# The attention outputs' turn kept in its own PSUM bank, with a new order of steps

**Trace summary.** One profiled execution on the slowest core, in us unless ns is written; L12 is line 12 of the kernel. 1 busy time (PEld: TensorE's weight loads), 2 busy tenths in 40 slices (PEclk: granted clock), 3 DMA queues, 4 the chain that ended last, 5 costly groups with the idle time before them and its releaser, 6 DMA issues.

```text
span 507.8 us, 8609 instructions
## 1 busy us (share of the span) xinstructions
PE 462.9 (91%) x3072; PEld 220.4 (43%) x3072; DVE 431.2 (85%) x812; ACT 265.4 (52%) x416; POOL 269.0 (53%) x229
## 2 busy tenths in 40 slices
PE   3998988999889999998899999999899899999986
PEld 2755444445344434454344444454434334433332
DVE  2735677798999999889979999979999999997894
ACT  1255553353676654346566654526775475357621
POOL 6311530364562558815645654814775759357962
PEclk9999997699999999999989999999999999999998
DMA  8800246926372521023067254121555135113100
GB/s 280 318 12 1 57 131 132 176 72 170 83 132 73 112 68 44 1 71 100 0 170 151 57 86 89 39 70 43 149 132 121 25 72 132 51 41 88 43 14 28
DMA packets 49889, 46.14 MB, mean 91 GB/s; under 512 B 6360, under 2 KB 39480, under 8 KB 49208
## 3 DMA queue, kind: packets, MB, share of 16 engines
q1 hardware_dynamic: 49848, 45.61, 35.8%
HBM read 37.47 MB, written 7.60 MB: 89 GB/s over the span
## 4 chain that ended last, share of the span: by engine, by line
PE 59%; DVE 27%; issue 5%; POOL 4%; ACT 2%; DMA 1%; SPq 1%; DVEq 0%; POOLq 0%; ACTq 0%
PE bank L779 8%; PE bank L791 6%; PE bank L770 6%; PE scores L810 6%; PE bank L865 4%; DVE h L1291 4%; DVE nmax L1315 4%; DVE h L1298 3%; PE scores L705 3%; PE scores L696 3%; PE scores L720 3%; PE scores L699 3%; PE scores L744 3%; PE scores L804 2%; DVE nmaxf L1315 2%
## 5 line engine op out<-in xcount | busy, mean ns | idle before, releaser
L1107 POOL TENSOR_TENSOR gb<-gb,wb 128x512 f32<-128x512 f32 x64 | 83.6, 1307 | 99.8 <-ACT gb L1006 83.9
L1021 ACT ACTIVATE pk<-scores 128x1024 f32<-128x1024 f32 x96 | 95.7, 1023 | 49.0 <-PE scores L810 48.6
L1100 POOL TENSOR_SCALAR_AFFINE_SELECT pk<-pk 128x512 f32<-128x512 f32 (+1 forms) x96 | 83.0, 871 | 54.1 <-ACT pk L1021 53.8
L1003 ACT ACTIVATE gt<-bank,bgh 128x512 f32<-128x512 f32 (+1 forms) x68 | 46.8, 688 | 75.5 <-PE bank L770 55.9
L1315 DVE TENSOR_REDUCE nmax<-scores 128x8 f32<-128x1024 f32 x64 | 76.8, 1214 | 6.5 <-PE scores L810 6.2
L779 PE MATMUL bank<-xnt,wu 128*128 128x512 f32 x128 | 70.0, 629 | 5.4 <-DVE h L1298 5.2
L770 PE MATMUL bank<-xnt,wg 128*128 128x512 f32 x128 | 70.2, 630 | 0.5 <-DVE hs L1298 0.3
L791 PE MATMUL bank<-h,wd 128*128 128x512 f32 x128 | 68.1, 628 | 0.6 <-DVE h L1298 0.5
L1298 DVE SCALAR_TENSOR_TENSOR h<-bank,bu,h 128x512 f32<-128x512 f32 x64 | 48.1, 751 | 10.1 <-PE bank L779 8.2
L1291 DVE SCALAR_TENSOR_TENSOR h<-gt,gb 128x512 f32<-128x512 f32 x64 | 52.1, 814 | 0.4 <-POOL gb L1107 0.4
L1111 POOL TENSOR_TENSOR orms<-oms,minus_half 128x32 f32<-128x32 f32 x8 | 43.8, 5481 | 7.8 <-DVE oms L1347 7.7
(11 more groups left out here) (258 smaller groups left out, 713.0 us busy)
## 6 DMA issues: line engine op xcount, KB each, us to landing
wb<-wt_scratch SPq DMA_DIRECT2D x64, 256.0 KB, 4.1
parts_scratch<-parts SPq DMA_DIRECT2D x48, 128.0 KB, 2.4
qa<-parts_scratch SPq DMA_DIRECT2D x32, 96.0 KB
ka<-parts_scratch SPq DMA_DIRECT2D x32, 96.0 KB
qa<-parts_scratch SPq DMA_DIRECT2D x32, 64.0 KB
ka<-parts_scratch SPq DMA_DIRECT2D x32, 64.0 KB
ha<-in_wkq SPq DMA_DIRECT2D x1, 1024.0 KB, 5.0
wb<-in_wvo SPq DMA_DIRECT2D x1, 1024.0 KB, 7.6
```

Of the source, the lines that this page charges most:

```text
L1003: A(gt[0:rows, c % 2, :], bank[5][0:rows, :], ACT.Tanh, bias=bgh[0:rows, j:j + 1], scale=0.5).then_inc(s_gate_act, 1)
L1021: A(dst.rearrange("p (h m) q -> p m h q", m=2), pairs[pair_of(step)][:, :, :].rearrange("p m (h q) -> p m h q", q=cols), ACT.Exp, scale=SC ...
L1100: pool.affine_select(out=dst, in_=dst, compare_op=ALU.is_ge, fill=0.0, base=0, pattern=[[0, heads], [1, P]], channel_multiplier=-1).then_i ...
L1107: pw(gb[:, c % 2, :], gb[:, c % 2, :], wb[:, k % 2, j % 2, :], ALU.mult).then_inc(s_ga_done, 1)
```

**Old kernel.**

- time, median of 3: 509.58 us (508.74 to 510.84)
- profiled execution: its own time, its span: 509.87 us, 507.8 us
- TensorE busy: 462.9 us (91%)
- VectorE busy: 431.2 us (85%)
- ScalarE busy: 265.4 us (52%)
- GpSimd busy: 269.0 us (53%)
- mean granted TensorE clock: 0.979
- chain that ended last: TensorE 59%, VectorE 27%, issue 5%, GpSimd 4%

**Task.**

```python
x = x + s * g                      # layer 0: attention times silu(mixture of 8 experts)
xn = _layernorm(x, axis=-1)        # layer 1 from here
Q1, Q2 = jnp.split(Q, 2, axis=-1)
K1, K2 = jnp.split(K, 2, axis=-1)
A1 = jnp.where(causal, jnp.einsum('bhnd,bhmd->bhnm', Q1, K1) * scaling, -jnp.inf)
A2 = jnp.where(causal, jnp.einsum('bhnd,bhmd->bhnm', Q2, K2) * scaling, -jnp.inf)
attn = jax.nn.softmax(A1, axis=-1) - lam * jax.nn.softmax(A2, axis=-1)
O = jnp.einsum('bhnm,bhmd->bhnd', attn, V)
rms = jnp.sqrt(jnp.mean(O * O, axis=-1, keepdims=True) + EPS)
O = O / rms * rms_scale * (1.0 - LAMBDA_INIT)
...
w_full = w_full.at[jnp.arange(T)[:, None], top_i].set(top_w)     # top 8 of 32 experts
shared = jnp.dot(silu(jnp.dot(x, Wg_s) + bg_s) * (jnp.dot(x, Wu_s) + bu_s), Wd_s) + bd_s
gate = silu(jnp.einsum('th,ehi->eti', x, Wg) + bg[:, None, :])
up = jnp.einsum('th,ehi->eti', x, Wu) + bu[:, None, :]
down = jnp.einsum('eti,eih->eth', gate * up, Wd) + bd[:, None, :]
routed = jnp.einsum('te,eth->th', w_full, down)
```

**Change tried.**

`back` no longer turns the bank into an SBUF tile. It turns bank 4 into itself, the reciprocals, both products and the last operation read PSUM, the product of the second softmax is written back to PSUM, and only the first one goes to SBUF. The product of all 16 blocks becomes two products of 8 blocks each. The semaphore `o_read`, which freed bank 4 after the turn, is gone: the next user of the bank now waits for `oc_done`, counted by the last operation of `back`. `PROGRAM` has the same steps in another order; three stretches of both lists are shown, the start of chunk 0's experts first, then a stretch of chunk 1, then the end.

```diff
 PROGRAM = order("""
-    turn0/2 store/0 back0/1 fetch/0/0 norm1/1 keys0/2 weights1/0 wb/0 values1/0 gate/0 wb/1 scale1/1 fetch/0/1
-    max/0/0/0/0 max/0/0/0/1 max/0/0/0/2 max/0/0/1/0 max/0/0/1/1 gate/1 max/0/0/1/2 max/0/0/2/0 max/0/0/2/1 max/0/0/2/2
-    wb/2 turn1/1 up/0 max/0/0/3/0 queries1/1 max/0/0/3/1 up/1 max/0/0/3/2 gate/2 down/0 max/0/1/0/0 up/2 max/0/1/0/1
-    gate/3 keys1/1 up/3 max/0/1/0/2 gate/4 down/1 down/2 down/3 wb/3 gate/5 minus/0/0 up/4 max/0/1/1/0 max/0/1/1/1
+    fetch/0/0 out0/1 choose1/0 keys0/2 back0/1 max/0/0/0/0 max/0/0/0/1 weights1/0 wb/0 wb/1 max/0/0/0/2 gate/0
+    max/0/0/1/0 max/0/0/1/1 max/0/0/1/2 max/0/0/2/0 max/0/0/2/1 max/0/0/2/2 max/0/0/3/0 max/0/0/3/1 max/0/0/3/2
+    fetch/0/1 up/0 gate/1 values1/0 down/0 minus/0/0 gate/2 norm1/1 up/1 max/0/1/0/0 max/0/1/0/1 gate/3 wb/2 up/2
+    down/1 score/0/0/0/0 max/0/1/0/2 gate/4 max/0/1/1/0 max/0/1/1/1 down/2 max/0/1/1/2 wb/3 score/0/0/0/1 up/3
...
-    weights1/2 gate/32 max/2/0/1/0 max/2/0/1/1 values/1/1/0 score/1/1/2/0 score/1/1/2/1 back/1/1/0 up/31 picks0/3
-    max/2/0/1/2 values/1/1/1 score/1/1/2/2 gate/33 back/1/1/1 max/2/0/2/0 score/1/1/3/0 down/30 up/32 score/1/1/3/1
+    score/1/1/1/1 gate/27 score/1/1/1/2 values/1/1/0 score/1/1/2/0 norm/1/0 back/1/1/0 down/25 wb/14 gate/28 keys0/3
+    up/27 gate/29 max/2/0/0/0 wb/15 max/2/0/0/1 values/1/1/1 score/1/1/2/1 router0/3 down/26 up/28 score/1/1/2/2
...
-    wb/31 gate/63 score/3/1/2/2 score/3/1/3/0 back/3/1/1 down/60 down/61 turn/3/0 up/62 score/3/1/3/1 gate/64 up/63
-    values/3/1/2 back/3/1/2 score/3/1/3/2 gate/65 up/64 values/3/1/3 back/3/1/3 gate/66 down/62 norm/3/1 down/63 fin/2
-    up/65 gate/67 down/64 up/66 up/67 down/65 down/66 turn/3/1 down/67 out1/3 end/3 fin/3
+    up/63 score/3/1/3/0 score/3/1/3/1 values/3/1/2 score/3/1/3/2 back/3/1/2 gate/65 up/64 values/3/1/3 back/3/1/3
+    gate/66 down/62 down/63 down/64 norm/3/1 up/65 gate/67 fin/2 up/66 up/67 turn/3/1 down/65 down/66 down/67 out1/3
+    end/3 fin/3
...
-        ot = sb("ot", [P, 2 * BLOCKS, QUAD])
         rl1 = sb("rl1", [P, 2 * BLOCKS])
-        o12 = sb("o12", [P, 2 * BLOCKS, DV])
+        o1 = sb("o1", [P, BLOCKS, DV])
...
             elif kind == "values":
-                pe.wait_ge(s_o_read, group(c, *rest) + 1)
+                pe.wait_ge(s_oc_done, group(c, *rest) + 1)
...
                     dve.wait_ge(s_pv_ps, n + 1)
-                    V.transpose(ot[:, :, :].rearrange("p n r -> p (n r)"), bank[4]).then_inc(s_o_read, 1)
-                    dve.wait_ge(s_o_read, n + 1)
-                    link(V.reciprocal(rl1[:, :], ot[:, :, DV]))
-                    if n:
-                        dve.wait_ge(s_oc_done, n)
-                    link(V.tensor_tensor(o12[:, :, :], ot[:, :, 0:DV], wide(rl1[:, :], DV), ALU.mult))
+                    link(V.transpose(bank[4], bank[4]))
+                    blocks = bank[4].rearrange("p (n r) -> p n r", r=QUAD)
+                    link(V.reciprocal(rl1[:, :], blocks[:, :, DV]))
+                    V.tensor_tensor(blocks[:, BLOCKS:, 0:DV], blocks[:, BLOCKS:, 0:DV], wide(rl1[:, BLOCKS:], DV), ALU.mult)
+                    link(V.tensor_tensor(o1[:, :, :], blocks[:, 0:BLOCKS, 0:DV], wide(rl1[:, 0:BLOCKS], DV), ALU.mult))
                     dst = oc[:, 2 * b:2 * b + 2, :].rearrange("p s (n r) -> p s n r", r=QUAD)[:, g // 2, :, g % 2 * DV:g % 2 * DV + DV]
-                    V.scalar_tensor_tensor(out=dst, in0=o12[:, BLOCKS:, :], scalar=lamq[:, g:g + 1], in1=o12[:, 0:BLOCKS, :],
+                    V.scalar_tensor_tensor(out=dst, in0=blocks[:, BLOCKS:, 0:DV], scalar=lamq[:, g:g + 1], in1=o1[:, :, :],
                                            op0=ALU.mult, op1=ALU.add).then_inc(s_oc_done, 1)
```

More of the change, by code:

```diff
@@ L79 @@
 PROGRAM = order("""
-    load/0 load/1 norm0/0 scale0/0 turn0/0 keys0/0 router0/0 inner0/0 picks0/0 norm0/1 scores0/0 scale0/1 hidden0/0
-    turn0/1 probs0/0 keys0/1 router0/1 inner0/1 hidden1/0 scores0/1 out0/0 setup/0 back0/0 norm1/0 picks0/1 load/2
-    scale1/0 norm0/2 probs0/1 hidden0/1 turn1/0 router1/0 queries1/0 hidden1/1 scale0/2 keys1/0 choose1/0 out0/1
-    turn0/2 store/0 back0/1 fetch/0/0 norm1/1 keys0/2 weights1/0 wb/0 values1/0 gate/0 wb/1 scale1/1 fetch/0/1
-    max/0/0/0/0 max/0/0/0/1 max/0/0/0/2 max/0/0/1/0 max/0/0/1/1 gate/1 max/0/0/1/2 max/0/0/2/0 max/0/0/2/1 max/0/0/2/2
@@ L85 @@
-    wb/2 turn1/1 up/0 max/0/0/3/0 queries1/1 max/0/0/3/1 up/1 max/0/0/3/2 gate/2 down/0 max/0/1/0/0 up/2 max/0/1/0/1
-    gate/3 keys1/1 up/3 max/0/1/0/2 gate/4 down/1 down/2 down/3 wb/3 gate/5 minus/0/0 up/4 max/0/1/1/0 max/0/1/1/1
-    wb/4 up/5 gate/6 router1/1 store/1 down/4 max/0/1/1/2 gate/7 up/6 max/0/1/2/0 max/0/1/2/1 gate/8 up/7 down/5
-    down/6 max/0/1/2/2 max/0/1/3/0 wb/5 gate/9 up/8 score/0/0/0/0 max/0/1/3/1 gate/10 max/0/1/3/2 up/9 score/0/0/0/1
-    down/7 score/0/0/0/2 gate/11 wb/6 score/0/0/1/0 down/8 minus/0/1 wb/7 choose1/1 down/9 score/0/0/1/1 score/0/0/1/2
@@ L90 @@
[L90 to L104, removed]
@@ L105 @@
-    score/1/0/3/1 router0/3 inner0/3 score/1/0/3/2 store/2 values/1/0/2 gate/29 back/1/0/2 up/28 score/1/1/0/0
-    score/1/1/0/1 fetch/2/0 values/1/0/3 back/1/0/3 score/1/1/0/2 down/27 score/1/1/1/0 wb/15 up/29 score/1/1/1/1
-    max/2/0/0/0 gate/30 scores0/3 max/2/0/0/1 up/30 down/28 gate/31 down/29 score/1/1/1/2 norm/1/0 max/2/0/0/2
-    weights1/2 gate/32 max/2/0/1/0 max/2/0/1/1 values/1/1/0 score/1/1/2/0 score/1/1/2/1 back/1/1/0 up/31 picks0/3
-    max/2/0/1/2 values/1/1/1 score/1/1/2/2 gate/33 back/1/1/1 max/2/0/2/0 score/1/1/3/0 down/30 up/32 score/1/1/3/1
@@ L110 @@
[L110 to L129, removed]
@@ L130 @@
-    gate/59 down/55 down/56 down/57 minus/3/1 up/58 score/3/0/3/2 gate/60 values/3/0/2 score/3/1/0/0 back/3/0/2 up/59
-    score/3/1/0/1 score/3/1/0/2 values/3/0/3 score/3/1/1/0 wb/29 gate/61 wb/30 score/3/1/1/1 score/3/1/1/2 back/3/0/3
-    values/3/1/0 norm/3/0 up/60 down/58 down/59 back/3/1/0 gate/62 up/61 score/3/1/2/0 score/3/1/2/1 values/3/1/1
-    wb/31 gate/63 score/3/1/2/2 score/3/1/3/0 back/3/1/1 down/60 down/61 turn/3/0 up/62 score/3/1/3/1 gate/64 up/63
-    values/3/1/2 back/3/1/2 score/3/1/3/2 gate/65 up/64 values/3/1/3 back/3/1/3 gate/66 down/62 norm/3/1 down/63 fin/2
@@ L135 @@
-    up/65 gate/67 down/64 up/66 up/67 down/65 down/66 turn/3/1 down/67 out1/3 end/3 fin/3
+    load/0 load/1 norm0/0 scale0/0 turn0/0 keys0/0 router0/0 norm0/1 inner0/0 picks0/0 scores0/0 scale0/1 hidden0/0
+    turn0/1 probs0/0 keys0/1 router0/1 inner0/1 hidden1/0 scores0/1 out0/0 setup/0 back0/0 norm1/0 picks0/1 probs0/1
+    scale1/0 hidden0/1 turn1/0 load/2 norm0/2 queries1/0 keys1/0 hidden1/1 scale0/2 router1/0 store/0 turn0/2
+    fetch/0/0 out0/1 choose1/0 keys0/2 back0/1 max/0/0/0/0 max/0/0/0/1 weights1/0 wb/0 wb/1 max/0/0/0/2 gate/0
@@ new lines @@
+    max/0/0/1/0 max/0/0/1/1 max/0/0/1/2 max/0/0/2/0 max/0/0/2/1 max/0/0/2/2 max/0/0/3/0 max/0/0/3/1 max/0/0/3/2
+    fetch/0/1 up/0 gate/1 values1/0 down/0 minus/0/0 gate/2 norm1/1 up/1 max/0/1/0/0 max/0/1/0/1 gate/3 wb/2 up/2
+    down/1 score/0/0/0/0 max/0/1/0/2 gate/4 max/0/1/1/0 max/0/1/1/1 down/2 max/0/1/1/2 wb/3 score/0/0/0/1 up/3
+    score/0/0/0/2 max/0/1/2/0 gate/5 max/0/1/2/1 score/0/0/1/0 values/0/0/0 score/0/0/1/1 scale1/1 up/4 turn1/1
+    back/0/0/0 score/0/0/1/2 down/3 score/0/0/2/0 max/0/1/2/2 gate/6 max/0/1/3/0 up/5 queries1/1 gate/7 max/0/1/3/1
@@ new lines @@
+    max/0/1/3/2 down/4 router1/1 score/0/0/2/1 score/0/0/2/2 down/5 minus/0/1 router0/2 up/6 inner0/2 values/0/0/1
+    wb/4 wb/5 back/0/0/1 score/0/0/3/0 gate/8 keys1/1 store/1 up/7 values/0/0/2 score/0/0/3/1 score/0/0/3/2 back/0/0/2
+    gate/9 down/6 score/0/1/0/0 up/8 score/0/1/0/1 values/0/0/3 score/0/1/0/2 fetch/1/0 choose1/1 score/0/1/1/0
+    gate/10 wb/6 scores0/2 score/0/1/1/1 down/7 up/9 gate/11 back/0/0/3 down/8 down/9 max/1/0/0/0 max/1/0/0/1 up/10
+    picks0/2 gate/12 max/1/0/0/2 max/1/0/1/0 values/0/1/0 score/0/1/1/2 up/11 back/0/1/0 score/0/1/2/0 score/0/1/2/1
@@ new lines @@
+    wb/7 gate/13 down/10 max/1/0/1/1 probs0/2 up/12 weights1/1 max/1/0/1/2 max/1/0/2/0 values/0/1/1 score/0/1/2/2
+    up/13 score/0/1/3/0 score/0/1/3/1 back/0/1/1 gate/14 down/11 max/1/0/2/1 max/1/0/2/2 down/12 gate/15 up/14
+    score/0/1/3/2 max/1/0/3/0 values/0/1/2 max/1/0/3/1 max/1/0/3/2 fetch/1/1 wb/8 wb/9 down/13 hidden0/2 back/0/1/2
+    minus/1/0 down/14 norm/0/0 max/1/1/0/0 max/1/1/0/1 values/0/1/3 back/0/1/3 norm/0/1 values1/1 up/15 score/1/0/0/0
+    max/1/1/0/2 gate/16 hidden1/2 up/16 turn/0/0 max/1/1/1/0 turn/0/1 down/15 gate/17 score/1/0/0/1 max/1/1/1/1
@@ new lines @@
+    down/16 gate/18 max/1/1/1/2 max/1/1/2/0 out1/0 end/0 score/1/0/0/2 up/17 score/1/0/1/0 max/1/1/2/1 values/1/0/0
+    max/1/1/2/2 down/17 fin/0 up/18 gate/19 max/1/1/3/0 max/1/1/3/1 back/1/0/0 up/19 gate/20 out0/2 max/1/1/3/2 up/20
+    back0/2 wb/10 down/18 gate/21 down/19 score/1/0/1/1 norm1/2 score/1/0/1/2 up/21 wb/11 scale1/2 down/20
```

(35 more changed lines are left out.)

**Predicted.** TensorE was taken as the tighter bound from 145 to 490 us, with VectorE nearly as full. Sum: 509.6 - 7 (VectorE) + 1 (bank 4) - 0.5 (list) = 503 us, 80% between 495 and 509.5.

**Effect.** The edit hardly moved the run time (-0.48%).

The kernel after took 506.19 us in the median of 19 runs (502.15 to 511.3), the kernel before 508.3 us in 19 runs beside it (504.85 to 510.88). The ratio is 0.9952, 95% interval 0.9928 to 0.9975: 0.48% or about 2.4 us faster, where 1.3% was forecast (503 us against 509.6 us).

What follows compares the result with a forecast made beforehand.

Steps and rivals of the forecast that it cites:

- Step 1: From 145 to 490 us TensorE is the tighter bound; about 40% of the VectorE saving, 7 us, reaches the end.
- Step 2: Last operation of `back`: its 756 ns, against 282 with one PSUM operand, read as waiting for SBUF while GpSimd works.
- Step 3: Each `back` falls from 2,348 to 1,816 ns of VectorE: 0.53 us less in each of 32, 17 us in all.
- Step 4: Bank 4's next users let in after 1.8 us of VectorE work instead of 0.7; charged 1 us.
- Step 5: The new list puts steps in other places without taking work away: a small gain of 0.5 us.
- The way in which it could have ended slower: TensorE waits at bank 4 in many groups, 10 us, only some 2 us come back: about 517 us; slower: 0.09.

**Why the forecast had the direction right and the gain too large.**

The change made the kernel 2.4 us faster (506.19 us, ratio 0.9952, 0.9928 to 0.9975), where 6.6 us were forecast (503 us against 509.6 us).

**The main cause.** The new `back` spends less VectorE time, because its operands in PSUM end its waits for SBUF, but it works inside the PSUM bank that TensorE's next `values` needs. A stand-in of about the same length (1.82 us against 1.91), with two reductions out of SBUF in place of the products and the difference, that left the bank after the turn made the kernel 6.5 us faster (0.9873, 0.9825 to 0.992); when the same stand-in held the bank to its end, 3.1 us were left (0.994, 0.9906 to 0.9974). So about half of what the shorter VectorE work is worth goes back through the hold of the bank, 3.4 us with 0.4 to 6.4 us by the intervals. The traces show the wait at `values`: 0.8 us with the early release, 3.4 us with the late one, and 3.4 us with the new `back` itself under the old list, which gained 3.9 us (0.9923, 0.9888 to 0.9957). A part of the price goes with a lower TensorE clock: behind a 2.0 us wait for `back` the granted clock was at its lower level, 1.2 GHz, for some 3 us in the trace with the late release, and the runs with the late release had a mean clock of 0.983 against 0.991 with the early one. At equal clock the two would differ by about 1.8 us, an estimate from how time and clock go together among the runs; that the wait makes the clock fall was not tried. The hold was priced under the old list only. Under the new one the kernel after waits at `values` 1.7 us for `back`, and the new `back` gains as much there as under the old list (0.9952 / 1.0026 = 0.9926).

**Step 1, TensorE is the tighter bound and the shorter VectorE work pays in part: right, the share of 40% partly by luck.** With nearly all of `back` behind the turn left out, 39 us less of `back` gave 8.5 us (0.9832, 0.9793 to 0.9871). With 17 us less it was 6.5 us, or 0.38 for each; the forecast gave its 40% no working. Some of that goes with a higher granted clock (0.991 in the mean against 0.985 before); at equal clock the two gains are about 5.7 and 9.1 us, 0.34 for each us of the 17 and 0.23 for each of the 39. So the first microseconds seem to be worth more than the rest, although the two intervals nearly meet. The forecast also took TensorE's own work as fixed: the same 3,072 matmuls kept it busy 455.3 us in the profiled execution with the early release, at a clock of 0.997, and 460.6 us in that with the late one, at 0.982.

**Step 2, the last operation of `back` waits for SBUF while GpSimd works: right.** Before it took 351 to 1,448 ns for 128 elements, after it 350 to 353 ns with one operand in PSUM. Of its 32 executions before, the 21 that took 600 ns or more all ran beside a GpSimd instruction on SBUF tiles that began before it or at most 0.04 us after. A product that takes 424 ns alone took 1.30 us when it began behind a GpSimd product. The Trainium skill, page "SBUF — State Buffer", section "Who interferes with whom", says that a VectorE instruction with two inputs in SBUF contends with a GpSimd instruction that reads SBUF, and one with at most one SBUF input, outside the 2-port modes, doesn't. The trace agrees: the reductions, with one input each, stayed between 424 and 429 ns.

**Step 3, 0.53 us less for each `back`, 17 us in all: somewhat too much.** It was 0.44 us, 14.0 us in all. The last operation was put at 282 ns, after an addition of two tensors of that size; with a scalar for each partition besides it took 351 ns. At 0.38 for each us the 14.0 are worth about 5.4 us, an estimate, and not 7.

**Step 4, a charge of 1 us for bank 4: the step that failed.** The forecast reasoned that a score or an expert matmul lies between two `values`. That is so in both lists, but it doesn't hide the hold where `back` begins late: in the kernel before, the turn began 0.25 us or more after the last matmul of `values` in 22 of 32 groups, and over 2 us after it in nine, as VectorE is above 90% busy there. The hold comes on top of that delay; this reading is from the traces. What the hold costs was tried. With the kernel before and only the release moved from the turn to the end of `back`, the time rose by 7.2 us (1.0141, 1.0104 to 1.0178) and TensorE's wait at `values` from 1.2 to 8.2 us. At the length of the new `back` the hold costs 3.4 us under the old list, with 0.4 to 6.4 us by the intervals, so at the lower end the charge could still have been near.

**Step 5, 0.5 us to be had from the new list: not seen, and it may cost some.** The list alone gave 1.0026 (0.9998 to 1.0055), and with the new `back` 0.9952 as against 0.9923 without it, another 1.0029. Both say about 0.3% or 1.4 us of cost, each within its own uncertainty of nothing. Both kernels with the new list ran at a lower mean granted clock (0.978, where the same two backs under the old list had 0.985), and at equal clock the list would gain 0.6 to 0.9 us, with an uncertainty of about 1 us. So its cost, if there is one, goes with the clock. Both also wait longer for the DMA of the keys (3.6 and 3.7 us, 0.5 us before) and less for the maxima's bank (3.1 and 3.7 us, 5.4 before). Behind the longest of these waits for the keys, 2.7 us in the kernel after, the clock was 0.50 from 420 to 424 us, while behind one of 2.0 us with the old `back` it stayed at 1.00. Which of these makes the difference was not tried by a kernel of its own.

**The sum with what was measured.** The new `back` with its hold gave -3.9 us and the list alone +1.3, together -2.6; measured -2.4. Split into the terms of the forecast it is less exact: about -5.4 for VectorE (forecast -7), +3.4 for the hold (+1) and +1.4 for the list (-0.5) make -0.6, and the intervals of the terms are wide enough for the difference. All three terms missed to the same side.

**The way in which it could have ended slower** (TensorE waiting in many of the 32 groups while the VectorE gain stays off the path) is real for the old `back` with the late release, where TensorE waited 8.2 us at `values` and the time rose. With a `back` of 1.82 us the same late release cost 3.4 us and still left a gain of 3.1 us; TensorE waited 4 times there, 3.4 us together.

**What to carry to other kernels.**

Working in place in a PSUM bank turns VectorE time into bank time. Before charging for it, don't count only what lies between two users of the bank in the list; ask how late the busy engine comes to the bank, and price the hold by a kernel that only moves the release. Compare the granted clock of the runs too: here 2.0 us of waiting for the bank were followed by some 3 us at the lower clock, and the kernel with the longer hold ran at a lower mean clock. An operation whose shortest time is far below its mean is waiting for something, and the shortest time is what to expect once the wait is gone.

**What the runs showed of the hardware that I had not expected.**

VectorE's turn of 32x32 blocks from a PSUM bank into itself takes 724 ns, hardly more than into SBUF (708 ns), and a product of 128 elements takes 299 ns into PSUM and 280 ns into SBUF. A part of the time that left `back` turned up in another VectorE instruction with two inputs in SBUF: the first step of `h` rose from 814 to 874 ns in the mean with the new `back` under the old list, 64 times, or 3.8 us of the 14.0 us saved. It took 809 to 814 ns in the three kernels with the old `back` and 832 to 874 in the five with a shorter one; that it took over waits for GpSimd is a reading:

```profile
L1289 DVE SCALAR_TENSOR_TENSOR h<-gt,gb 128x512 f32<-128x512 f32 x64 | 55.9, 874 | 0.4 <-POOL gb L1105 0.4
```
